# One pass over x: the Gram from four stationary operands per tile, channel sums as a side column, crop groups loaded interleaved

## The chip, the cores and the metric

The kernel runs on the 8 NeuronCores of one Trainium2 chip. Each core takes one image of the batch of eight, with no exchange between cores. Times are device microseconds of the slowest core. The profile is of one execution, on its slowest core.

## The reference, cut to what matters

Two layers are applied to x of shape (8, 128, 128, 256). The change touches only what the first needs: group statistics (`_gn`, 32 groups of 8 channels) and the channel Gram `s`. In the kernel both come from one matrix, S = sum over all 16384 positions of x x^T (256 x 256), and from the channel sums.

```python
def _gn(v, G=32, eps=1e-5):
    g = v.reshape(B_, H_, W_, G, C_ // G)
    m = jnp.mean(g, axis=(1, 2, 4), keepdims=True)
    s = jnp.var(g, axis=(1, 2, 4), keepdims=True)
    return ((g - m) / jnp.sqrt(s + eps)).reshape(v.shape)

def _L0_conv_ref(x, gamma):            # on _gn(x)
    xp = jnp.transpose(x, (0, 3, 2, 1))
    p = xp.reshape(b, c, w * h);  q = jnp.swapaxes(p, 1, 2)
    s = jnp.einsum('bcn,bnd->bcd', p, q)
    m = jax.nn.softmax(s, axis=-1)
    n = jnp.einsum('bnc,bcd->bnd', q, m)
    out = gamma * n_new + xp           # n_new: n laid out as xp

x = x + _L0_conv_ref(_gn(x), L0_conv_gamma)
x = x + _L1_conv_ref(_gn(x), w1, b1, w2, b2)
```

`_L1_conv_ref` takes the covariance of a 48 x 48 crop (rows 40 to 87 both ways), the Newton-Schulz square root of it, two small products and a gate. It comes after all that is changed.

## The kernel before, in words

**The pass over x.** x stays in SBUF (`xs`): partition = row h, then 128 tiles (one per column w) of 256 channels, fp32. Four tiles are a group; there are 32 groups (`GROUPS`). SP issues the loads ahead in the order of `LOADS`, mostly two groups (1 MB) at a time. `CHUNK_ORDER` sets which part of the image a group number means: all chunks outside the crop first, then the six crop chunks, which are groups 20 to 31.

For each group in turn:

- ScalarE copies x to f16, the *heads* (line 393 by way of `copy`), and counts `h_done`.
- VectorE forms x - heads in f16, the *rests* (line 573), and counts `l_done`. For twelve groups (`DVE_SUMS`) it also adds the group to `accd` in fp32 (line 578), for the channel sums. Behind group 28 it folds `accd` to 256 columns (lines 581 and 582).
- TensorE takes per tile the two halves of the heads as stationary operands and adds heads and rests products into the PSUM banks `G0` (512 columns, line 934) and `G1` (384 columns, line 935). The channel sums of the twenty other groups (`PE_SUMS`) are products with 32 columns of ones, in batches of two groups, into the four quadrants of bank `ROW` (line 925). A batch waits for the rests of its second group.

Heads and rests lie in `hl`, a ring of `HL` = 4 groups, except for eight groups (`KEPT`, here 20 to 27), which have places of their own in `kept`. A ring place is free when the Gram of its last group is read (`gram_read`). The last four groups (28 to 31) stay in the ring.

**What becomes of the crop.** The kept groups are transposed by DMA back into `xs` (SP's queue, line 326), each when its rests are ready; then SP issues the loads of the weights (331, 332), later the transposes of other tiles (335) and the stores (342). The four ring groups are transposed on TensorE instead (`r_step`, line 847) and copied by ScalarE. The crop's first product is at line 976.

**Behind the Gram.** ScalarE copies the quadrant sums and `G0` out, VectorE the parts of `G1` (`pieces`, lines 542 to 547). VectorE multiplies the diagonal blocks with the identity (586), TensorE transposes the heads-by-rests blocks (896 to 901) and makes rows of the sums (948 to 950) and of the diagonal (955), and VectorE adds up the matrix (`whole`, 554). From the rows come mean and variance (591 to 606), then the centred matrix and the softmax: `scores`, its maximum (623), the exponential on ScalarE (435).

The list `CHAIN` fixes which transposes (R, T), early output products (E) and staged groups (S) fill TensorE's waits in each later stage. The first, `asm`, holds the transposes of six of the eight pairs of ring tiles. TensorE issues them behind the diagonal's products. After the exponential comes the crop (from 88 us), the square root, the gate, and the output products (line 856), whose results VectorE adds `beta` to and SP stores.

Of the kernel before, what the change touches and what calls it, by code (L numbers as in the profile page):

```python
# [34 lines left out]
CHUNK_ORDER = OTHER_CHUNKS + CROP_CHUNKS  # L35
# [5 lines left out]
KEPT = range(GROUPS - HL - KEEP, GROUPS - HL)  # L41
# [10 lines left out]
DVE_SUMS = (2, 5, 8, 11, 14, 15, 18, 19, 22, 23, 26, 27)  # L52
PE_SUMS = tuple(g for g in range(GROUPS) if g not in DVE_SUMS)
PE_BATCHES = [PE_SUMS[i:i + 2] for i in range(0, len(PE_SUMS), 2)]
FOLD_AFTER = 28
# [80 lines left out]
def build(nc, x, gamma, w1, b1, w2, b2, out):  # L136
# [6 lines left out]
    with ctx:  # L143
# [10 lines left out]
        hl = parts[:, 0:HL * AG * 2 * C].rearrange("p (s t c) -> p s t c", s=HL, t=AG)  # L154
# [59 lines left out]
        A_v = accp[:, 0:KB * (C + 1)].rearrange("p (k c) -> p k c", k=KB)  # L214
        T0m, T1m = (accd[:, i * KB * C:(i + 1) * KB * C].rearrange("p (k c) -> p k c", k=KB) for i in range(2))
# [5 lines left out]
        def bank(name):  # L221
# [34 lines left out]
            "fold_d psum_done psum_read sums gram e0 e1 u0 u1 dgm diag ve r0 dgr0 r0row S Sc stat expo den W wsph wsp SW rows Q "  # L256
# [33 lines left out]
        def half_of(g):  # L290

            return keep[:, g - KEPT[0]] if g in KEPT else hl[:, g % HL]

        def ring_before(g):

            return g - HL - KEEP if g >= KEPT[-1] else g - HL

# [14 lines left out]
        def _(sp):  # L312
# [34 lines left out]
        def _(pool):  # L347
# [5 lines left out]
            g.memset(mask[:, :, :], 1.0)  # L353
            g.memset(nhalf[:, :], -0.5)
# [37 lines left out]
        def _(act):  # L392
# [26 lines left out]
            for gr in range(GROUPS):  # L419
                act.wait_ge(x_in[LOAD_OF[gr]], 16)  # L420
                if gr >= HL and gr not in KEPT:
                    act.wait_ge(gram_read, ring_before(gr) + 1)
                copy(half_of(gr)[:, :, 0:C], group_x(gr)).then_inc(h_done, 1)
# [6 lines left out]
            act.wait_ge(e["fold_d"], 1)  # L430
# [71 lines left out]
        def _(dve):  # L502
# [65 lines left out]
            for gr in range(GROUPS):  # L568
# [4 lines left out]
                tt(half_of(gr)[:, :, C:2 * C], x_g, half_of(gr)[:, :, 0:C], ALU.subtract).then_inc(l_done, 1)  # L573
                if gr in DVE_SUMS:
                    dve.wait_ge(x_in[LOAD_OF[gr]], 16)
                    dve.wait_ge(accd_done, DVE_SUMS.index(gr) + 1)
                    acc = accd[:, :].rearrange("p (t c) -> p t c", t=AG)
                    tt(acc, acc, x_g, ALU.add).then_inc(accd_done, 1)  # L578
                if gr == FOLD_AFTER:
                    dve.wait_ge(accd_done, len(DVE_SUMS) + 1)  # L580
# [3 lines left out]
            pieces("gram", ("e0", "e1", "u0", "u1"))  # L584
            for k in range(KB):
                tt(dgm[:, k], diag_blocks(k), ident2[:, :, :], ALU.mult).then_inc(e["dgm"], 1)

            dve.wait_ge(e["S"], 1)
            link(whole())
# [16 lines left out]
            link(stt(out=shcol[:, :], in0=mcol[:, :], scalar=-float(N), in1=scol[:, :], op0=ALU.mult, op1=ALU.add))  # L606
# [216 lines left out]
        def _(pe):  # L823
# [18 lines left out]
            def r_step(n, i):  # L842
# [3 lines left out]
                for b in range(8):  # L846
                    last = nc.tensor.transpose(ps[:, b * P:(b + 1) * P],
                                               hl[:, gr % HL, 2 * j + b // 4, (b % 4) * P:(b % 4 + 1) * P], ident16[:, :])
# [67 lines left out]
            def unused_products(ps, n):  # L916

                for _ in range(n):
                    mm(ps, ident16[:, :], hl[:, 0, 0, 0:C], start=True, stop=True)

            def channel_sums(batch):

                for gr in batch:
                    for t in range(AG):
                        last = mm(ROW[QUADRANT * t:QUADRANT * (t + 1), :], ones16[:, :], half_of(gr)[:, t, :],
# [212 lines left out]
```

## Time and profile before

| what | value |
|---|---|
| time, median of 3 runs | 220.4 us (218.37 to 220.78) |
| the profiled execution's own time | 219.18 us |
| its span on the slowest core (core 4) | 217.1 us |
| spans of the eight cores | 213.3 to 217.1 us |
| granted TensorE clock, mean of each core | 0.991 to 1.000 |
| busy: TensorE, VectorE, ScalarE, GpSimd | 197.6, 160.6, 94.8, 40.2 us |
| DMA | 47.96 MB, 221 GB/s on average |

The span runs from the first to the last instruction; the 2.1 us between it and the time lie around it. Matmul rows show a modelled end, so the pace of matmuls is read from the distance of their starts. An instruction of VectorE or ScalarE likewise overlaps the next by a little: three in a row of 1.22 us take 3.49 us.

### The profile page before, as it was taken

The page shows a single profiled execution, that of the slowest core. Times are in us where ns is not written, and L with a number is a line of the kernel's source. Part 1 is how long each engine was busy: PE and PEld are TensorE (multiplying, and loading weights), DVE is VectorE, ACT ScalarE, POOL GpSimd, SP SyncE. Part 2 cuts the span into 40 slices and gives each one's busy share as a digit, 9 for nine tenths or more (in the row PEclk, how much of TensorE's full clock was granted, in tenths as well). Part 3 has the DMA queues.
Part 4 walks back from the last instruction along what each step waited for, and adds up shares of the span by engine and source line. Part 5 has one row for each costly group of instructions (what it writes and reads, how often), then busy time and mean ns, then how long its engine had stood idle before and what let it go on. Part 6 is the DMA issues. An engine that isn't in the chain of part 4 may idle for free.

```text
span 217.1 us, 3728 instructions; the slowest of 8 cores (213.3 to 217.1 us)
## 1 busy us (share of the span) xinstructions
PE 197.6 (91%) x1502; PEld 142.1 (65%) x1502; DVE 160.6 (74%) x280; ACT 94.8 (44%) x130; POOL 40.2 (19%) x48
## 2 busy tenths in 40 slices
PE   2598997899999988999998999999999999999980
PEld 2343433344435767764566888899988888888870
DVE  4469768999993997798548566478489999975550
ACT  2446535765721493578833866766750000000000
POOL 3000000000000102100000100000039999993000
PEclk9999999999999999999999999999999999999996
DMA  6999699999999971204851099999979999999994
GB/s 140 250 316 326 209 326 340 335 344 317 241 226 165 234 112 35 60 18 83 165 97 28 8 188 193 125 219 213 181 136 279 378 327 334 355 336 349 346 344 158
DMA packets 63057, 47.96 MB, mean 221 GB/s; under 512 B 55872, under 2 KB 56384, under 8 KB 61376
## 3 DMA queue, kind: packets, MB, share of 16 engines
q1 hardware_dynamic: 61168, 40.90, 75.1%
q10 hardware_dynamic: 1872, 6.82, 9.3%
q8 instruction: 12, 0.20, 0.4%
q14 instruction: 5, 0.04, 0.1%
HBM read 17.30 MB, written 16.78 MB: 157 GB/s over the span
## 4 chain that ended last, share of the span: by engine, by line
PE 56%; DVE 6%; ACT 1%; issue 1%; DVEq 0%
PE TP L856 16%; PE G L856 8%; PE ROW L856 7%; PE X L856 4%; PE G L873 3%; PE MAT L856 3%; PE COL L881 2%; PE X L873 2%; PE G L995 2%; PE COL L976 2%; PE X L976 2%; PE G L996 1%; PE MAT L976 1%; PE ROW L887 1%; PE ROW L984 1%; ACT work L435 1%
## 5 line engine op out<-in xcount | busy, mean ns | idle before, releaser
L934 PE MATMUL G<-parts 128*128 128x512 f16 x96 | 37.4, 390 | 4.8 <-DVE parts L573 4.8
L573 DVE TENSOR_TENSOR parts<-xs,parts 128x1024 f16<-128x1024 f32 x24 | 28.6, 1221 | 10.8 <-ACT parts L393 10.8
L393 ACT ACTIVATE parts<-xs 128x1024 f16<-128x1024 f32 x24 | 24.2, 1049 | 21.9 <-DMA xs<-in_x 21.9
L935 PE MATMUL G<-parts 128*128 128x384 f16 x96 | 31.9, 332 | 0.0
L393 ACT ACTIVATE kept<-xs 128x1024 f16<-128x1024 f32 x26 | 26.9, 1048 | 5.5 <-DMA xs<-in_x 4.7
L521 DVE TENSOR_TENSOR kept<-xs,kept 128x1024 f16<-128x1024 f32 x18 | 21.9, 1223 | 8.4 <-ACT kept L393 8.3
L387 POOL TENSOR_TENSOR xs<-xs,rest 128x512 f32<-128x512 f32 x14 | 17.8, 1273 | 30.5 <-DVE wf L803 30.5
L934 PEld LDWEIGHTS G<-parts 128*128 128x128 f16 x96 | 9.5, 99 | 20.4 <-DVE parts L573 6.8
L856 PE MATMUL TP<-wsp,xs 128*128 128x256 f16 x180 | 21.9, 272 | 0.0
L856 PEld LDWEIGHTS TP<-wsp,xs 128*128 128x128 f16 x180 | 17.6, 100 | 3.2 <-issue 0.4
L856 PE MATMUL G<-wf,xs 128*128 128x256 f16 x156 | 18.2, 273 | 0.0
L389 POOL TENSOR_TENSOR xs<-xs,rest 128x512 f32<-128x512 f32 x14 | 17.8, 1272 | 1.1
L393 ACT ACTIVATE xs<-TP 128x512 f32<-128x512 f32 (+2 forms) x21 | 13.9, 680 | 8.4 <-PE TP L856 5.1
L856 PE MATMUL TP<-wf,xs 128*128 128x256 f16 x144 | 16.7, 273 | 0.0
L856 PEld LDWEIGHTS G<-wf,xs 128*128 128x128 f16 x156 | 15.3, 98 | 1.8
L856 PEld LDWEIGHTS TP<-wf,xs 128*128 128x128 f16 x144 | 14.1, 98 | 1.6
L578 DVE TENSOR_TENSOR rest<-rest,xs 128x1024 f32<-128x1024 f32 x12 | 14.6, 1221 | 0.0
L367 POOL TENSOR_TENSOR r0col<-vecol,nhalf 128x2 f32<-128x2 f32 x1 | 0.7, 711 | 72.8 <-DVE vecol L530 72.8
L935 PEld LDWEIGHTS G<-parts 128*128 128x128 f16 x96 | 9.6, 100 | 5.6 <-issue 0.5
L934 PE MATMUL G<-kept 128*128 128x512 f16 x32 | 12.2, 380 | 0.0
L819 DVE TENSOR_TENSOR xs<-G,rest 128x512 f32<-128x512 f32 x13 | 9.0, 692 | 3.3 <-PE G L856 3.1
L935 PE MATMUL G<-kept 128*128 128x384 f16 x32 | 10.4, 326 | 0.0
(232 smaller groups left out, 326.2 us busy)
## 6 DMA issues: line engine op xcount, KB each, us to landing
xs<-in_x SPq DMA_DIRECT2D x13, 1024.0 KB, 22.5
out<-xs SPq DMA_DIRECT2D x18, 512.0 KB, 8.2
out<-xs ACTq DMA_DIRECT2D x13, 512.0 KB, 9.4
xs<-in_x SPq DMA_DIRECT2D x6, 512.0 KB, 9.4
out<-xs SPq DMA_DIRECT2D x2, 256.0 KB, 4.1
xs<-kept SPq DMA_TRANSPOSE x26, 4.6
kept<-in_L_conv_w SPq DMA_DIRECT2D x16, 16.0 KB, 1.8
kept<-in_L_conv_w SPq DMA_DIRECT2D x1, 256.0 KB, 2.6
```

The source lines that it names most:

```text
L387: g.tensor_tensor(dst, dst, both_rows(alpha), ALU.mult).then_inc(scaled_pool, 1)
L389: g.tensor_tensor(dst, dst, both_rows(beta), ALU.add).then_inc(shifted_pool, 1)
L393: copy = lambda o, i: nc.scalar.activation(o, i, ACT.Copy)
L521: tt(at[:, :, C:2 * C], xs[:, t0:t0 + AG, :], at[:, :, 0:C], ALU.subtract).then_inc(sl_done, 1)
L573: tt(half_of(gr)[:, :, C:2 * C], x_g, half_of(gr)[:, :, 0:C], ALU.subtract).then_inc(l_done, 1)
L578: tt(acc, acc, x_g, ALU.add).then_inc(accd_done, 1)
L819: tt(xs[:, 2 * q:2 * q + 2, :], obanks[i % OBANKS][:, :].rearrange("p (t c) -> p t c", t=2), both_rows(beta), ALU.add).then_inc(late_done, 1)
L856: last = mm(ps[:, t * C:(t + 1) * C], part(k, a)[:, 2 * q + t, :], w[:, k, b, :], start=(j == 0), stop=(j + 1 == len(terms)))
L873: last = [mm(ps[m], lhs[:, k, m * P:(m + 1) * P], rhs[:, k, :], start=(k == 0), stop=(k == KB - 1)) for m in range(KB)]
L934: mm(G0[:, :], h[:, 0:P], h, **io)
L935: last = mm(G1[:, 0:3 * P], h[:, P:C], h[:, P:2 * C], **io)
L976: last = mm(ps, wsp[:, k, w, m * P:(m + 1) * P], part(k, a)[:, CR0 + w0:CR0 + w0 + n, CR0:CR0 + CROP], start=(t == 0), stop=(t + 1 == len( ...
```

## The change

1. **The Gram.** Per tile there are now four stationary operands: the two halves of the heads and the two halves of the rests. The moving operand is the heads alone. The products go to four banks: heads-by-heads to `G0` and `G1`, rests-by-heads to `ROW` and `MAT` (`E_v` when copied out). The matrix is S = G + E + E^T; rests-by-heads is transposed where heads-by-rests was.
2. **Channel sums.** A ring tile is 514 elements wide instead of 512 (`PITCH`), with a column of ones at element 1, right ahead of the heads. The moving operand starts there and has 257 columns, so column 0 of each bank collects channel sums. Kept groups have no such column: they move 256 columns into columns 1 to 256, and their sums are made by VectorE in `accd`, eight groups instead of twelve. Ahead of the last group two fp32 products of one column add `accd` to column 0 of `G0` and `G1`. The quadrant batches, their copy and the three products that summed them are gone.
3. **Order of loads.** The crop chunks are spread: the kept groups are now 16, 17, 20, 21, 22, 23, 26 and 27, and the last four groups are again crop groups in the ring.
4. **Behind the Gram.** The sums per channel are read from column 0 (no row-to-column pass); the row of sums comes from a product with a scaled identity (`dgs`); the diagonal is taken from the finished matrix. ScalarE copies 257 columns of `ROW`, VectorE 257 of `MAT`. ScalarE no longer waits for the fold ahead of `asm`.

```diff
-CHUNK_ORDER = OTHER_CHUNKS + CROP_CHUNKS
+CHUNK_ORDER = OTHER_CHUNKS[:8] + CROP_CHUNKS[:1] + OTHER_CHUNKS[8:9] + CROP_CHUNKS[1:3] + OTHER_CHUNKS[9:] + CROP_CHUNKS[3:]
-KEPT = range(GROUPS - HL - KEEP, GROUPS - HL)
+KEPT = [g for g in range(GROUPS - HL) if GROUP_ORDER[g] * AG // CT in CROP_CHUNKS]
+RING = [g for g in range(GROUPS) if g not in KEPT]
-DVE_SUMS = (2, 5, 8, 11, 14, 15, 18, 19, 22, 23, 26, 27)
-FOLD_AFTER = 28
+PITCH = 2 * C + 2
+FOLD_AFTER = 29
...
+            return keep[:, KEPT.index(g)] if g in KEPT else hl[:, RING.index(g) % HL, :, 2:PITCH]
...
+            g.memset(hl[:, :, :, 1:2], 1.0)
...
             for gr in KEPT:
                 t0 = GROUP_ORDER[gr] * AG
                 sp.wait_ge(l_done, gr + 1)
-                if gr in DVE_SUMS:
-                    sp.wait_ge(accd_done, DVE_SUMS.index(gr) + 2)
+                sp.wait_ge(accd_done, KEPT.index(gr) + 2)
...
-            act.wait_ge(e["psum_done"], 1)
-            copy(accp[:, 0:2 * C], ROW[:, :]).then_inc(e["psum_read"], 1)
             act.wait_ge(e["gram"], 1)
-            copy(e0[:, :], G0[:, :]).then_inc(e["e0"], 1)
+            copy(E_v[:, 0, :], ROW[:, 0:C + 1]).then_inc(e["e0"], 1)
...
+            cp(E_v[:, 1, :], MAT[:, 0:C + 1]).then_inc(e["e1"], 1)
+            dve.wait_ge(e["e0"], 1)
+            dve.wait_ge(e["e1"], 1)
+            for k, first in enumerate((G0, G1)):
+                last = tt(U_v[:, k, :], first[:, 0:C + 1], E_v[:, k, :], ALU.add)
+            link(last)
+            for k in range(KB):
+                last = ts(dgr[:, k, :], ident[:, :], U_v[:, k, 0:1], None, ALU.mult)
+            last.then_inc(e["dgs"], 1)
             dve.wait_ge(e["S"], 1)
+            for k in range(KB):
+                last = tt(Sc[:, k, :], U_v[:, k, 1:C + 1], halves[k][:, 0:C], ALU.add)
+            link(last)
+            for k in range(KB):
+                tt(dgm[:, k, 0, :], Sc[:, k, k * P:(k + 1) * P], ident[:, :], ALU.mult).then_inc(e["dgm"], 1)
             dve.wait_ge(e["sums"], 1)
             v.reduce_sum(gst[:, 0, :], groups(ROW[:, 0:C]), AX.X)
-            for last in row_to_column(scol, ROW[:, 0:C]):
-                link(last)
...
             for gr in range(GROUPS):
                 pe.wait_ge(l_done, gr + 1)
+                if gr == GROUPS - 1:
+                    pe.wait_ge(e["fold_d"], 1)
+                    for k, ps in enumerate((G0, G1)):
+                        mm(ps[:, 0:1], accd[:, k * P:(k + 1) * P], onesf[:, 0:1], start=False, stop=False)
                 for t in range(AG):
-                    mm(G0[:, :], h[:, 0:P], h, **io)
-                    last = mm(G1[:, 0:3 * P], h[:, P:C], h[:, P:2 * C], **io)
+                    half = half_of(gr)[:, t, :]
+                    ones = 0 if gr in KEPT else 1
+                    moving = half[:, 0:C] if gr in KEPT else hl[:, RING.index(gr) % HL, t, 1:2 + C]
+                    for b, ps in enumerate((G0, G1, ROW, MAT)):
+                        last = mm(ps[:, 1 - ones:C + 1], half[:, b * P:(b + 1) * P], moving, **io)
```

TensorE, the start of the Gram (`parts` holds the ring), before: the four tiles of group 0, the batch of sums of groups 0 and 1, group 1.

```order
L934 MATMUL G0<-parts 128x512
L935 MATMUL G1<-parts 128x384
L934 MATMUL G0<-parts 128x512
L935 MATMUL G1<-parts 128x384
L934 MATMUL G0<-parts 128x512
L935 MATMUL G1<-parts 128x384
L934 MATMUL G0<-parts 128x512
L935 MATMUL G1<-parts 128x384
L925 MATMUL ROW<-parts,ones16 32x512 x8
L934 MATMUL G0<-parts 128x512
L935 MATMUL G1<-parts 128x384
```

After:

```order
L946 MATMUL G0<-parts 128x257
L946 MATMUL G1<-parts 128x257
L946 MATMUL ROW<-parts 128x257
L946 MATMUL MAT<-parts 128x257
L946 MATMUL G0<-parts 128x257
L946 MATMUL G1<-parts 128x257
L946 MATMUL ROW<-parts 128x257
L946 MATMUL MAT<-parts 128x257
L946 MATMUL G0<-parts 128x257
L946 MATMUL G1<-parts 128x257
```

Two products per tile have become four, each with its own weights, and no batch stands between the groups.

VectorE in the pass, before, groups 12 to 23. Line 573 forms rests, line 578 adds the group to `rest` (that is `accd`).

```order
L573 TENSOR_TENSOR parts<-xs,parts 128x4x256 x3
L578 TENSOR_TENSOR rest<-rest,xs 128x1024
L573 TENSOR_TENSOR parts<-xs,parts 128x4x256
L578 TENSOR_TENSOR rest<-rest,xs 128x1024
L573 TENSOR_TENSOR parts<-xs,parts 128x4x256 x3
L578 TENSOR_TENSOR rest<-rest,xs 128x1024
L573 TENSOR_TENSOR parts<-xs,parts 128x4x256
L578 TENSOR_TENSOR rest<-rest,xs 128x1024
L573 TENSOR_TENSOR kept<-xs,kept 128x4x256 x3
L578 TENSOR_TENSOR rest<-rest,xs 128x1024
L573 TENSOR_TENSOR kept<-xs,kept 128x4x256
L578 TENSOR_TENSOR rest<-rest,xs 128x1024
```

After, groups 0 to 22 (line 578 forms rests, 582 adds):

```order
L578 TENSOR_TENSOR parts<-xs,parts 128x4x256 x16
L578 TENSOR_TENSOR kept<-xs,kept 128x4x256
L582 TENSOR_TENSOR rest<-rest,xs 128x1024
L578 TENSOR_TENSOR kept<-xs,kept 128x4x256
L582 TENSOR_TENSOR rest<-rest,xs 128x1024
L578 TENSOR_TENSOR parts<-xs,parts 128x4x256 x2
L578 TENSOR_TENSOR kept<-xs,kept 128x4x256
L582 TENSOR_TENSOR rest<-rest,xs 128x1024
L578 TENSOR_TENSOR kept<-xs,kept 128x4x256
L582 TENSOR_TENSOR rest<-rest,xs 128x1024
L578 TENSOR_TENSOR kept<-xs,kept 128x4x256
```

The sixteen groups ahead of group 16 have no sum any more, and each kept group has one behind its rests.

TensorE from the last tile of the Gram to the first transposes of ring pairs, before:

```order
L934 MATMUL G0<-parts 128x512
L935 MATMUL G1<-parts 128x384
L948 MATMUL ROW<-rest,onesf 128x256
L949 MATMUL ROW<-work,share 128x256
L950 MATMUL ROW<-work,share 128x256
L896 MATMUL MAT<-ident,e1 128x128
L897 MATMUL X0<-ident,e1 128x128
L899 MATMUL MAT<-ident,e0 128x128
L901 MATMUL X0<-ident,e0 128x128
L955 MATMUL COL<-dgm,onesf 128x128 x4
L847 MATMUL TP0<-ident16,parts 128x128 x8
```

After:

```order
L946 MATMUL MAT<-parts 128x257
L953 MATMUL MAT<-ident,work 128x128
L953 MATMUL X0<-ident,work 128x128
L956 MATMUL MAT<-ident,work 128x128
L956 MATMUL X0<-ident,work 128x128
L920 MATMUL ROW<-dgr,onesf 128x128 x2
L961 MATMUL COL<-dgm,onesf 128x128 x2
L860 MATMUL TP0<-ident16,parts 128x128 x8
```

The three products of the sums are gone; a scaled identity makes the row (line 920) behind the transposes, and the diagonal takes two products instead of four.

## Rows read from the trace of the kernel before

**Rows 1.** Page, part 2: TensorE's granted clock, 40 slices.

```profile
PEclk9999999999999999999999999999999999999996
```

**Rows 2.** Chain of waits from 88 us: start us, us, engine, output tile, line.

```profile
88.20 1.09 PE X L976 x6
...
142.33 0.79 PE COL L881 x8
...
209.75 1.32 PE G L856 x12
```

**Rows 3.** Timeline of ScalarE: start us, us, instruction [idle before, releaser].

```profile
12.24 1.06 ACT L393 ACTIVATE parts<-xs 128x1024 f16<-128x1024 f32 x1 [0.72 <-DMA xs<-in_x]
...
38.15 2.00 ACT L393 ACTIVATE parts<-xs 128x1024 f16<-128x1024 f32 x2 [1.49 <-DMA xs<-in_x]
...
56.98 3.90 ACT L393 ACTIVATE parts<-xs 128x1024 f16<-128x1024 f32 x4 [1.16 <-DMA xs<-in_x]
```

**Rows 4.** Timeline of VectorE, 35 to 66 us.

```profile
35.75 1.23 DVE L573 TENSOR_TENSOR parts<-xs,parts 128x1024 f16<-128x1024 f32 x1 [0.53 <-ACT parts L393]
...
47.11 3.49 DVE L573 TENSOR_TENSOR kept<-xs,kept 128x1024 f16<-128x1024 f32 x3
50.52 1.22 DVE L578 TENSOR_TENSOR rest<-rest,xs 128x1024 f32<-128x1024 f32 x1
...
61.87 0.69 DVE L581 TENSOR_TENSOR rest<-rest 128x512 f32<-128x512 f32 x1
...
62.94 3.49 DVE L573 TENSOR_TENSOR parts<-xs,parts 128x1024 f16<-128x1024 f32 x3
```

**Rows 5.** Timeline of TensorE at the end of the Gram.

```profile
67.89 0.62 PE L925 MATMUL ROW<-parts,ones 128*32 128x512 f16 x8
68.44 0.39 PE L934 MATMUL G<-parts 128*128 128x512 f16 x1
...
68.83 0.38 PE L934 MATMUL G<-parts 128*128 128x512 f16 x1
...
69.21 0.38 PE L934 MATMUL G<-parts 128*128 128x512 f16 x1
...
69.80 0.33 PE L935 MATMUL G<-parts 128*128 128x384 f16 x1
```

**Rows 6.** Groups by line and form, 120 to 140 us: busy us, mean ns.

```profile
L873 PE MATMUL G<-work,rest 128*128 128x257 f32 x16 | 4.3, 380 | 0.0
L873 PE MATMUL G<-Q,rest 128*128 128x256 f32 x16 | 4.3, 379 | 0.0
```

**Rows 7.** SP's queue: the first kept transpose in the timeline, then line 326.

```profile
48.36 10.96 SPq L326 DMA_TRANSPOSE xs<-kept  x1
...
L326 SPq DMA_TRANSPOSE xs<-kept x8: 2140/2490/10957, 48.4 to 74.7; - x8
...
DMA to landing us min/median/max: 4.4/5.1/13.1
```

**Rows 8.** Timeline of VectorE behind the Gram.

```profile
70.16 0.42 DVE L542 COPY e<-G 128x256 f32<-128x256 f32 x1 [3.73 <-PE G L935]
...
71.96 0.41 DVE L554 TENSOR_TENSOR work<-e,MAT 128x256 f32<-128x256 f32 x1
72.29 0.42 DVE L554 TENSOR_TENSOR work<-e,X 128x256 f32<-128x256 f32 x1
...
73.67 0.42 DVE L596 TENSOR_REDUCE gst<-COL 128x32 f32<-128x256 f32 x1
...
76.20 0.48 DVE L610 TENSOR_SCALAR dgr<-ident,r0col 128x128 f32<-128x128 f32 x2
```

**Rows 9.** Timeline of TensorE: first transposes of ring pairs.

```profile
73.09 1.06 PE L847 MATMUL TP<-ident,parts 128*128 128x128 f16 x16
```

**Rows 10.** Timeline of ScalarE: last ring pairs, and the exponential.

```profile
77.45 1.97 ACT L393 ACTIVATE xs<-TP 128x1024 f16<-128x1024 f16 x2
79.53 0.60 ACT L435 ACTIVATE work<-work,nmx,r0col 128x256 f32<-128x256 f32 x1
```

More of the change, by code:

```diff
@@ L255, in build @@
         e = {n: sem("e_" + n) for n in (
[L256 removed]
+            "fold_d dgs sums gram e0 e1 dgm diag ve r0 dgr0 r0row S Sc stat expo den W wsph wsp SW rows Q "
             "qrow ve1 r1 nb1 srow_ps quarters cov srow c0e c1e cu0 cu1 td tr_ps itr trm sq covS cent A T0 y h1ps hb z zb ez dga alpha q wfh "
@@ L605, in _ @@
             ts(nmcol[:, :], mcol[:, :], -1.0, None, ALU.mult)
-            link(stt(out=shcol[:, :], in0=mcol[:, :], scalar=-float(N), in1=scol[:, :], op0=ALU.mult, op1=ALU.add))
+            link(stt(out=shcol[:, :], in0=mcol[:, :], scalar=-float(N), in1=sums, op0=ALU.mult, op1=ALU.add))
             dve.wait_ge(e["r0"], 1)
@@ L918, in unused_products @@
                 for _ in range(n):
[L919 to L925, printed above, removed]
-                                  start=(gr == PE_SUMS[0]), stop=(gr == PE_SUMS[-1]))
-                return last
+                    mm(ps, ident16[:, :], hl[:, 0, 0, 2:2 + C], start=True, stop=True)
@@ L933, in _ @@
                     io = dict(start=(gr == 0 and t == 0), stop=(gr == GROUPS - 1 and t == AG - 1))
-                    mm(G0[:, :], h[:, 0:P], h, **io)
-                    last = mm(G1[:, 0:3 * P], h[:, P:C], h[:, P:2 * C], **io)
-                for batch in PE_BATCHES:
-                    if gr == batch[0]:
-                        pe.wait_ge(l_done, batch[1] + 1)
-                        sums = channel_sums(batch)
-                        if batch is PE_BATCHES[-1]:
-                            sums.then_inc(e["psum_done"], 1)
-                        else:
-                            last = sums
@@ L952, in _ @@
-            pe.wait_ge(e["dgm"], 2)
+                    for b, ps in enumerate((G0, G1, ROW, MAT)):
+                        last = mm(ps[:, 1 - ones:C + 1], half[:, b * P:(b + 1) * P], moving, **io)
+                last.then_inc(gram_read if gr + 1 < GROUPS else e["gram"], 1)
+            top, low = halves
+            tr = nc.tensor.transpose
+            pe.wait_ge(e["e1"], 1)
+            for m, ps in enumerate((top, low)):
+                tr(ps[:, P:C], E_v[:, 1, 1 + m * P:1 + (m + 1) * P], ident[:, :])
@@ L953, in _ @@
+            pe.wait_ge(e["e0"], 1)
+            for m, ps in enumerate((top, low)):
+                last = tr(ps[:, 0:P], E_v[:, 0, 1 + m * P:1 + (m + 1) * P], ident[:, :])
+            last.then_inc(e["S"], 1)
+            row_from_diagonal("dgs", ROW[:, 0:C], "sums")
             for k in range(KB):
-                for a in range(2):
-                    last = mm(COL[:, C + k * P:C + (k + 1) * P], onesf[:, :], dgm[:, k, a, :], start=(a == 0), stop=(a == 1))
+                pe.wait_ge(e["dgm"], k + 1)
+                last = mm(COL[:, C + k * P:C + (k + 1) * P], onesf[:, :], dgm[:, k, 0, :], start=True, stop=True)
```

38 lines of the change are left out of this document (15 added, 23 removed).

## The prediction

> **What bounds the kernel now.** I read the slices of the page first, for the clock: granted at full speed until the last slice [rows 1]. Then the chain of waits [rows 2]. From 88.20 us on it is TensorE's almost without a break, so whatever delays TensorE's arrival there by 1 us delays the end by 1 us. Everything the change touches lies before that point, in the pass over x (0 to 70 us) and the statistics behind it (70 to 80 us).
>
> The pass is a pipeline of 32 groups: load, ScalarE heads, VectorE rests, TensorE Gram. In the ScalarE timeline [rows 3] the reader sees the loads' pace: the pair of groups 16 and 17 starts when its load lands at 38.15 us and groups 28 and 29 at 56.98 us, so 18.83 us for 12 groups, 1.57 us each. In VectorE's [rows 4], two facts. One operation on a group, rest or sum, takes a slot of (50.52 - 47.11) / 3 = 1.137 us. And VectorE stops waiting at 35.75 us, at group 14: from there it runs without a gap until 66.4 us (18 rests, 8 sums and the fold: 26 x 1.137 + 1.07 = 30.6). The fold is 62.94 - 61.87 = 1.07 us. In TensorE's [rows 5] a tile (512 and 384 columns) takes 69.21 - 68.83 = 0.38 us, a group 1.51 us, a batch of channel sums 68.44 - 67.89 = 0.55 us, and the last Gram product starts at 69.80 us and gives way at 69.96 us. So TensorE ends 3.6 us behind VectorE; both bind, in turn.
>
> **The Gram's columns.** Removed: 896 columns per tile and ten batches of sums, in all 32 x 1.51 + 10 x 0.55 = 53.8 us. Added: 16 products of 257 columns per group (256 for kept ones). No row of before has f16 products of 257 columns from a start at an odd element. The nearest is 12 products of 256 columns, each with its own weight load, in 1.31 us [rows 2], 0.109 us each, weight loads covered. I take 0.1095 us: 1.752 us a group, 56.1 us in all. TensorE thus gets 2.3 us more work, not less. The bounds: 0.107 us (256 columns at 2.4 GHz with nothing between; nothing in the trace is quicker) and 0.216 us, if reading from an odd element halves the rate (257 columns at 1.2 GHz). I stay at the low end, since fp32 products of 257 columns, whose second operand row starts 4 bytes past an 8-byte step, take 380 ns against 379 for 256 [rows 6]. That row says nothing of a 2-byte step, nor of a stationary operand 4 bytes in.
>
> **VectorE's sums.** Twelve become eight, but where they lie counts. The four of groups 2, 5, 8 and 11 and those of 14, 15, 18, 19 go; 16, 17, 20, 21 come. In the first third VectorE waits for data anyway, so four of them save nothing. In the busy stretch, before has 8 sums (14, 15, 18, 19, 22, 23, 26, 27) and after also has 8, all from group 16 on. After, VectorE is through with group 15 at 38.0 us and idles until the heads of 16 are there: 38.15 + 1.06 (one ScalarE copy [rows 3]) = 39.2 us. From there it has 16 rests, 8 sums, and the fold: 24 x 1.137 + 1.07 = 28.4, end 67.6 us. **That is 1.2 us later than before**, although a third of the sums are gone.
>
> **TensorE against it.** I replayed the pipeline group by group: ScalarE starts a group when it has landed and the last copy is out (3.90 / 4 = 0.975 us), VectorE when the heads are there (1.137 us, ready 0.085 us after), TensorE when the rests are ready plus 0.07 us; ring groups also wait for the Gram four ring groups back. The landing times are those of ScalarE's waits. Applied to before, it gives a Gram end of 70.1 us against 69.96 in the trace. Applied to after: group 24 starts at 56.4 us when its rests are ready, and from there TensorE is itself the bound: 56.4 + 8 x 1.752 = 70.4 us. Added on that path are two fp32 products of one column (the kept groups' sums), 0.4 us by eight passes of such in 0.79 us, two passes a product [rows 2]. The fold is done before, at 65.4 us, so its wait costs nothing. The Gram ends at 70.8 or 70.9 us: **+0.9 us**.
>
> Ring waits don't bind, by the same replay: group 18 reuses group 12's place, free since 35.9 us. ScalarE ahead of group 28 waits for group 18's Gram, 46.8 us. The memset of ones on GpSimd is behind idle time (TensorE's first group starts at 9 us).
>
> **Kept groups earlier.** They are transposed by DMA behind SP's queue. All loads are issued by 32 us, so no load is queued behind a new wait on SP; the eight transposes, the weights and later stores are. The first transpose of before was issued at 48.36 us, needed 10.96 us to issue and 13.1 us to land [rows 7]: it stood behind the loads, while the landings kept their pace (3.14 us a pair over all of rows 3). After, it would be issued at 41.5 us, when group 16's sum is done, and stand there too. The eight then go at 2.5 us each as before, so they finish when they did before, near 80 us (the eighth was issued at 74.7 us, and 5.1 us is the median to landing), and their reader, the crop product at 88.20 us [rows 2], doesn't wait. The interleaving is worth 0 us; without that cover it would be up to 7 us of either sign (48.4 - 41.5 us, first issue to first issue).
>
> **The statistics.** Before, VectorE starts on the Gram at 70.16 us and reaches the reduction of the squares' row at 73.67 us, 3.51 us later [rows 8]. After, counted from its start: copy of 257 columns 0.42; two additions at 0.33 apart and 0.42 long, with a 0.04 link, to 1.21; two scaled identities (0.48 for two, [rows 8]), next issue at 1.65; two additions to 2.40; two diagonal products to 2.90; then the two fp32 products of the diagonal on TensorE, to 3.4. The reduction starts at about 3.45: -0.06 us: ten operations stand ahead of it in both, the two row-to-column passes having gone and the two scaled identities come, and the diagonal now stands behind the whole matrix instead of ahead of it. TensorE pays for that: its transposes of ring pairs begin behind the diagonal's products, before at 73.09 - 70.16 = 2.93 us [rows 9], after at about 3.24. ScalarE copies those pairs in six slots that ended at 77.45 + 1.97 = 79.42 us, and the exponential starts at 79.53 [rows 10]: 0.1 us of slack. So 0.31 us late comes through as 0.23 us. After the exponential both kernels issue the same.
>
> **Sum.** +0.9 (Gram) +0.2 (statistics) = +1.1 us. The profiled execution took 219.18 us (217.1 span, 2.1 around it), so 220.3 us; the median of the three runs, 220.4, lies 1.2 above that execution, and on it I forecast **221.5 us**, 0.5% slower, which counts as no change: within 1% (2.2 us) a measurement here hardly tells.
>
> **Rivals.**
> *The odd start costs (slower).* Were ring products to stream from the odd element at a lower rate, TensorE is the bound, and each further nanosecond per product is soon worth 0.36 us. By the same replay 0.117 us adds 1.1 us, from which point it is slower by over 1%; 0.125 us gives 225.6; halving gives about 272. For it: no row shows such a read. Against it: rows 6, and no row where a start mattered. Chance 0.09.
>
> *The clock gives way (slower).* The granted clock is full through 100 us of gapless products of 256 columns [rows 1, 2], with all eight cores at 0.991 or more; the new Gram is the same kind of work. Were TensorE at its lower level of 1.2 GHz through the whole Gram, a product would take 0.214 us and the time would be that of halving, 272 us; for a part of it, in proportion. Chance 0.02. The Trainium skill, "TensorE: Matmul & The Clock Gate", Part 1, Seeing it yourself, says to budget an all-core kernel of dense products at 13/16 of the full clock. By that rule a product would take 0.135 us, the Gram would end at 80.0 us and the kernel take about 230.7 us; the trace disagrees, since its own dense stretch ran at the full clock.
>
> *Transposes get among the loads (slower).* From 41.5 to 57 us five or so are issued. If they took turns with the loads, five times 2.5 us would delay the last landing by up to 12.5 us, and the last groups have 4 us of slack in the replay (heads at 58.0, VectorE at 62.0), so up to +8.5: 230. The 10.96 us of rows 7 speaks against it. It decides by more than 1% from the second or third transpose that gets ahead. Chance 0.05.
>
> *A longer tail behind the Gram.* The new chain crosses between VectorE and TensorE three times (heads-by-rest blocks, sums, diagonal). If each crossing costs 0.4 us more than I gave, 222.7. Chance 0.12.
>
> *Less work wins (faster).* If VectorE never held TensorE up, TensorE would run on from group 12 (34.1 us): 20 x 1.752 + 0.4 = 35.4, end 69.5 us, 0.4 us sooner than before. With the tail at no cost that is 220.0 us. For 218.2 or less, products would have to be quicker than any in the trace, or landings earlier. Chance 0.14, of which 0.05 over 1%.
>
> *The side column does nothing of note.* It costs 384 x 0.4 ns = 0.16 us and replaces 5.5 us; it does what it says, but the four-way Gram takes that back. That is inside the forecast.
>
> **Chances and range.** Forecast (219.8 to 222.6) 0.58. Faster by over 1%: 0.05. Within 1%: 0.58, 0.09 of less work winning and 0.06 of the longer tail's small end: 0.73. Slower: the rest of the tail 0.06 with 0.09, 0.02 and 0.05: 0.22. The range from 219.2 to 225.5 us leaves out 0.06 below and the large prices above (some 0.1).
>
> **What would show it.** In the profile after: products of 257 columns every 0.1095 us; VectorE without a gap from 39.2 to 67.6 us; TensorE's last group ending near 70.9; the first transpose issued near 41.5 and landing near 61; the exponential 9.6 us behind the Gram. I am wrong if the products' pace is above 0.117 us, if landings after 42 us spread beyond 3.2 us, or if TensorE has gaps after 88 us.

## The result and the profile after

The changed kernel took 223.25 us (median of 4 runs, 221.67 to 226.3), the kernel before 219.38 us on the same chip: ratio 1.018, 95% interval 1.0117 to 1.0243. Run again in more rounds it took 220.35 us, ratio **1.0122 (1.0059 to 1.0185)**, while the kernel before against itself gave 1.0001 (0.9962 to 1.004). So the change makes the kernel 1.2% slower by the longer measurement and 1.8% by the first; both intervals lie above 1. In some executions of either kernel some cores have a mean granted clock of only 0.82 to 0.87 and the time is near 240 us; the ratios given here leave these out, but some medians below do not.

The execution profiled after the change took 226.3 us (span 224.2 on core 2). The granted clock, to be set beside [rows 1]:

```profile
PEclk9979998899999999999999999999999999999997
```

Two dips, at slices 3 and 7 to 8. ScalarE's timeline shows what lies ahead of the second, to be set beside [rows 3] (start, us, instruction, idle before and its releaser):

```profile
25.71 2.00 ACT L401 ACTIVATE parts<-xs 128x1024 f16<-128x1024 f32 x2 [0.48 <-DMA xs<-in_x]
35.02 2.00 ACT L401 ACTIVATE parts<-xs 128x1024 f16<-128x1024 f32 x2 [7.30 <-DMA xs<-in_x]
39.65 2.00 ACT L401 ACTIVATE parts<-xs 128x1024 f16<-128x1024 f32 x2 [2.62 <-DMA xs<-in_x]
43.20 2.00 ACT L401 ACTIVATE kept<-xs 128x1024 f16<-128x1024 f32 x2 [1.55 <-DMA xs<-in_x]
```

Group 12 landed 9.3 us behind group 10 on this core (4.4 us on the mean of the cores of before). TensorE's timeline behind that gap:

```profile
37.39 0.56 PE L946 MATMUL G<-parts 128*128 128x257 f16 x2 [4.52 <-DVE parts L578]
...
39.03 0.64 PE L946 MATMUL G<-parts 128*128 128x257 f16 x2
...
39.89 0.64 PE L946 MATMUL G<-parts 128*128 128x257 f16 x2
...
41.27 0.39 PE L946 MATMUL G<-parts 128*128 128x257 f16 x2
...
41.71 0.39 PE L946 MATMUL G<-parts 128*128 128x257 f16 x2
```

A tile is four products. At 39.03 it takes 0.86 us, 0.215 us a product (the level of 1.2 GHz), from 41.27 on 0.44 us, 0.11 us a product (2.4 GHz). The granted clock was 0.50 from 38 to 40 us and 1.00 from 41 us on. So behind the idle 4.52 us one group, four tiles in 3.4 us, ran at half the pace. That is one core of one execution; the gap's average counts below. VectorE's timeline on the same core, for [rows 4] and [rows 8]:

```profile
44.28 1.23 DVE L578 TENSOR_TENSOR kept<-xs,kept 128x1024 f16<-128x1024 f32 x1 [1.19 <-ACT kept L401]
45.43 1.22 DVE L582 TENSOR_TENSOR rest<-rest,xs 128x1024 f32<-128x1024 f32 x1
...
69.27 0.68 DVE L585 TENSOR_TENSOR rest<-rest 128x512 f32<-128x512 f32 x1
...
70.33 2.35 DVE L578 TENSOR_TENSOR parts<-xs,parts 128x1024 f16<-128x1024 f32 x2
76.20 0.43 DVE L589 COPY work<-MAT 128x257 f32<-128x257 f32 x1 [3.51 <-PE MAT L946]
...
77.52 0.48 DVE L597 TENSOR_SCALAR dgr<-ident,work 128x128 f32<-128x128 f32 x2
...
79.79 0.42 DVE L609 TENSOR_REDUCE gst<-COL 128x32 f32<-128x256 f32 x1 [0.27 <-PE COL L961]
```

From the rests of group 16 at 44.28 us VectorE runs without a gap to 72.68 us, 28.4 us, and starts on the Gram 3.52 us after that. TensorE at the end of the Gram, for [rows 5] and [rows 9], and SP's first kept transpose (core 0) and ScalarE's exponential, for [rows 7] and [rows 10]:

```profile
73.86 0.50 PE L939 MATMUL G<-onesf,rest 128*128 128x1 f32 x4
74.23 0.38 PE L946 MATMUL G<-parts 128*128 128x257 f16 x2
...
75.88 0.28 PE L946 MATMUL MAT<-parts 128*128 128x257 f16 x1
...
79.59 0.61 PE L860 MATMUL TP<-ident,parts 128*128 128x128 f16 x8
```

```profile
L333 SPq DMA_TRANSPOSE xs<-kept x8: 1871/2638/19269, 40.3 to 77.2; - x8
```

```profile
83.93 1.97 ACT L401 ACTIVATE xs<-TP 128x1024 f16<-128x1024 f16 x2
85.74 0.64 ACT L440 ACTIVATE work<-work,nmx,r0col 128x256 f32<-128x256 f32 x1
```

The chain that ended last, for [rows 2] (start, us, what), is TensorE's from 106 us to the end. From 94 to 106 us it runs through VectorE's work on the crop, as it does in before_again, and TensorE then waits only 0.4 us for it:

```profile
107.21 1.09 PE MAT L982 x6
...
145.28 1.31 PE ROW L869 x12
...
216.13 1.32 PE G L869 x12
```

**Where the time is.** One core's landings differ between executions by more than the change moves, so I compare means over the eight cores of one execution each. Columns, us: start of the heads of group 12; VectorE's first copy of the Gram less that start; from that copy to the exponential; from there to VectorE's last addition of the output; from that addition's end to the span's end (the drain); span.

| kernel | heads 12 | to the copy | to the exponential | to the last addition | drain | span |
|---|---|---|---|---|---|---|
| before | 30.24 | 38.60 | 9.36 | 132.3 | 4.79 | 215.3 |
| before_again | 29.49 | 38.57 | 9.37 | 132.3 | 4.25 | 213.9 |
| after | 31.13 | 39.75 | 9.63 | 132.5 | 6.13 | 219.1 |
| after_again | 29.77 | 39.51 | 9.71 | 132.5 | 5.06 | 216.5 |
| after_old_order | 29.98 | 41.12 | 9.73 | 132.4 | 5.03 | 218.3 |
| after_no_sums | 30.10 | 38.66 | 9.79 | 132.3 | 4.28 | 215.1 |
| before_new_order | 29.61 | 38.66 | 9.36 | 132.3 | 4.68 | 214.6 |
| after_kept_early | 29.31 | 42.48 | 9.72 | 132.4 | 6.14 | 220.1 |
| before_small_last | 27.91 | 38.68 | 9.37 | 132.3 | 4.95 | 213.2 |
| after_small_last | 27.69 | 40.06 | 9.54 | 132.5 | 6.05 | 215.8 |
| after_warm_tail | 29.71 | 39.65 | 9.54 | 132.5 | 4.94 | 216.3 |
| after_both | 27.99 | 40.15 | 9.54 | 132.5 | 4.52 | 214.7 |
| before_fetch_shift | 29.35 | 38.85 | 9.36 | 132.3 | 4.47 | 214.3 |

From before_again to after_again the mean span grows by 2.56 us: landings 0.28, the Gram 0.94, up to the exponential 0.34, up to the last addition 0.2, the drain 0.81. Two of these are less firm than they look. The profiles of the kernel before have mean drains of 4.25 to 4.95 us, those of the changed kernel and its variants below 4.28 to 6.14. And counted from the heads of group 16 instead of 12, the copy is 0.75 us later in both pairs of profiles, so 0.2 to 0.4 us of the Gram's term are landings between the two.

### The profile page after: what moved, and what is told of

Same layout as the page of the kernel before. It is cut to its first block, busy times and chain, and to the rows that moved or that the text cites. A ratio compares the mean times of both kernels' runs of the same rounds, so it can differ in the third digit from the quotient of the medians.

```text
span 224.2 us, 4060 instructions; the slowest of 8 cores (216.3 to 224.2 us)
## 1 busy us (share of the span) xinstructions
PE 201.2 (90%) x1676; PEld 167.4 (75%) x1676; DVE 156.1 (70%) x274; ACT 93.9 (42%) x129; POOL 40.3 (18%) x49
## 4 chain that ended last, share of the span: by engine, by line
PE 57%; DVE 15%; DMA 12%; SPq 6%; ACT 4%; issue 2%; POOL 0%; DVEq 0%; ACTq 0%
PE TP L869 14%; DMA xs<-in_x 12%; PE G L869 8%; PE ROW L869 7%; SPq L322 5%; PE X L869 4%; PE G L946 3%; DVE rest L582 3%; PE G L886 3%; PE MAT L869 3%; ACT xs L401 2%; PE COL L894 2%; DVE kept L578 2%; PE X L886 2%; DVE parts L697 2%
## 5 line engine op out<-in xcount | busy, mean ns | idle before, releaser
L946 PE MATMUL G<-parts 128*128 128x257 f16 x192 | 39.1, 287 | 7.8 <-DVE parts L578 7.7
L946 PE MATMUL MAT<-parts 128*128 128x257 f16 x96 | 27.6, 287 | 0.0
L946 PE MATMUL ROW<-parts 128*128 128x257 f16 x96 | 27.6, 287 | 0.0
L946 PE MATMUL G<-kept 128*128 128x256 f16 x64 | 12.3, 274 | 0.1
L946 PEld LDWEIGHTS ROW<-parts 128*128 128x128 f16 x96 | 9.8, 102 | 1.7
L946 PEld LDWEIGHTS MAT<-parts 128*128 128x128 f16 x96 | 9.8, 102 | 1.6
```

The source lines that it names most:

```text
L946: last = mm(ps[:, 1 - ones:C + 1], half[:, b * P:(b + 1) * P], moving, **io)
```

## The experiments

**Both kernels again.** No edit.

> The kernel before once more, for a second set of eight cores: ratio 1.00. It says how far landings (group 12 at 28.7 to 31.8 us, group 16 at 35.1 to 38.1 us), the copy of the Gram (67.7 to 70.2 us) and the drain (3.7 to 6.1 us) differ from run to run. If one core shows a landing gap of 9 us here too, the gap of the changed kernel's core 2 is not the change's (against theory B).

> The changed kernel once more, for an undisturbed profile. Theory A (VectorE's stack: the sums now lie all behind group 16, so VectorE ends 28.4 us after the heads of group 16): on every core VectorE's last rests end 29.5 us after the landing of group 16, the Gram is copied 3.5 us after that, and the exponential starts 9.55 us after the copy, against 9.36 before; with landings of group 16 as before (mean 36.6 us) the copy comes at 69.6 to 70.1, 1.3 us later than before, and the kernel takes 1.5 us more, ratio 1.007. Theory B (landings: the new order or the earlier transposes delay the loads): group 16 lands at 38 us or later on most cores and the ratio stays at 1.018. Theory C (stores: the end is set by the stores' drain, which grew): the drain behind the last addition is 1 us longer than before on most cores.

Measured: 217.87 us (ratio 1.0001, given above) and 220.35 us (1.0122). The loss repeats without the long gap of core 2: there group 12's heads start at 29.8 us on average. So the gap is a part of the first result, not the cause of the loss.

**The Gram: sums left out.** The eight additions of kept groups to `accd` are gone, and with them the waits on them ahead of the fold and of SP's transposes. The kernel leaves out the channel sums of these groups; the fold stays.

```diff
-                if gr in KEPT:
-                    dve.wait_ge(accd_done, KEPT.index(gr) + 1)
-                    acc = accd[:, :].rearrange("p (t c) -> p t c", t=AG)
-                    tt(acc, acc, x_g, ALU.add).then_inc(accd_done, 1)
...
```

> The changed kernel without VectorE's eight sums of the kept groups (their channel sums are left out of the statistics; everything else is issued as it was). Theory A: VectorE no longer holds TensorE up; TensorE itself bounds from group 12 on, and the replay gives a Gram end 1.1 us earlier, so 1.1 us below the changed kernel and about level with the kernel before. If VectorE's stack were the whole loss: 3.9 us below the changed kernel. If TensorE alone is the bound: the same time as the changed kernel.

Measured: 220.16 us, ratio 1.0109 (1.0046 to 1.0171). VectorE's timeline (core 1) shows it waiting for TensorE now:

```profile
62.75 2.35 DVE L577 TENSOR_TENSOR parts<-xs,parts 128x1024 f16<-128x1024 f32 x2
70.99 0.42 DVE L584 COPY work<-MAT 128x257 f32<-128x257 f32 x1 [5.88 <-PE MAT L941]
```

The copy comes 38.66 us behind group 12, as before: VectorE's sums behind group 16 carry 0.85 us of the Gram's +0.94, and TensorE with four stationary operands alone costs next to nothing there. The ratio doesn't show that 0.85 us (0.4%): it is nearly the changed kernel's, and its interval is 1.2% wide. The finding rests on the eight cores of one profile.

**The Gram: order of loads.** The changed kernel with the old order; the kernel before with the new one; and the changed kernel with the kept groups at 4 to 11.

```diff
-CHUNK_ORDER = OTHER_CHUNKS[:8] + CROP_CHUNKS[:1] + OTHER_CHUNKS[8:9] + CROP_CHUNKS[1:3] + OTHER_CHUNKS[9:] + CROP_CHUNKS[3:]
+CHUNK_ORDER = OTHER_CHUNKS + CROP_CHUNKS                                          # after_old_order
+CHUNK_ORDER = OTHER_CHUNKS[:2] + CROP_CHUNKS[:4] + OTHER_CHUNKS[2:] + CROP_CHUNKS[4:]   # after_kept_early
```

> The changed kernel with the old order of chunks: kept groups 20 to 27 again, whose eight sums lie behind each other. Theory A: VectorE's stretch from group 20 has 12 rests, 8 sums and the fold, 23.8 us after the heads of group 20, ending 1.4 us later than with the new order; the Gram ends 1.1 us later, time 1.1 us above the changed kernel. Theory B (the order disturbs the landings): landings as before, and 2 us below the changed kernel. If the order is indifferent: the same time.

> The kernel before, with its own Gram, sums and statistics, but the crop chunks spread as in the change. Theory A: VectorE has the same sums at the same group numbers, so nothing moves but the first kept transposes' issue (48 to 40 us), which is behind the loads and not waited for: ratio 1.00. If the order or the earlier transposes disturb the loads or the later transposes: the copy of the Gram minus the landing of group 12 stays at 38.6 us, but landings come later, or the drain grows by 0.8 us as in the changed kernel.

> The changed kernel with the kept groups at 4 to 11, so that their eight sums lie where VectorE waits for landings. The replay gives VectorE's end 0.8 us earlier than in the changed kernel, but TensorE held up at groups 5 to 12 by the sums (each pair of groups then needs 4.6 us of VectorE against 3.15 us of landing), and a Gram end 1.0 us later: time 1 us above the changed kernel. If only the stack behind group 16 counted: 1 us below it.

Measured: after_old_order 223.82 us, 1.0255 (1.0177 to 1.0333); before_new_order 218.1 us, 1.0005 (0.9959 to 1.0051); after_kept_early 241.79 us median, 1.0259 (1.0165 to 1.0353). In the kernel before, the order is worth nothing. In the changed kernel it saves 1.6 us of Gram (41.12 against 39.51, some 0.4 us of it from landings that were later between groups 12 and 20): with all eight sums at groups 20 to 27, VectorE needs 24.9 us behind group 20's heads, and those land at 42.9 us. Kept groups at 4 to 11 are worse still, 42.48, three us above the changed kernel where one was expected. There VectorE gives 2.27 us to each of eight groups in a row, TensorE falls behind and then sets the pace through the ring. ScalarE's timeline (core 6):

```profile
38.08 1.06 ACT L401 ACTIVATE parts<-xs 128x1024 f16<-128x1024 f32 x1 [3.55 <-PE MAT L946]
39.85 1.06 ACT L401 ACTIVATE parts<-xs 128x1024 f16<-128x1024 f32 x1 [0.71 <-PE MAT L946]
```

A group every 1.77 us is 16 products of 0.1106 us. Here TensorE is the bound from 36 us on, and eight sums in a row are not free ahead of group 12 either.

**The landings: small loads last.** `b1c`, `b2c` and `gam`, three small transfers issued behind the eighth load, go behind the last, in either kernel.

```diff
-                if i == 7:
+                if i == len(LOADS) - 1:
```

> The kernel before with its three small loads (two biases, gamma) issued behind the last load of x instead of behind the eighth. In every profile so far groups 12 and 13 land 4.4 us or more behind groups 10 and 11, where the other pairs follow in 3.15 us. If the small loads make that gap: it closes, group 12 lands 1.2 us earlier, the Gram is copied 1.0 to 1.2 us earlier and the kernel is 1 us quicker. If the gap is the queue's own: nothing changes.

> The same move in the changed kernel, whose gap is longer on average (4.8 to 5.5 us in four profiles of its kind, with single cores at 6 to 9 us) than in the kernel before (4.4). If the small loads make the gap and the changed kernel suffers more from it: landings become alike, the copy comes 1.5 us earlier, and its distance to the kernel before with the same move falls to 1 us in the Gram, about 2 us in all. If the long gaps come from something else: they stay.

Measured: the kernel before 216.49 us, **0.9934 (0.9894 to 0.9974)**; the changed kernel 241.78 us median, 1.0094 (1.0011 to 1.0178). ScalarE's timeline, first of after_again, then of before_small_last (core 6 in both), groups 10 and 12:

```profile
24.96 2.00 ACT L401 ACTIVATE parts<-xs 128x1024 f16<-128x1024 f32 x2 [0.47 <-DMA xs<-in_x]
30.96 2.00 ACT L401 ACTIVATE parts<-xs 128x1024 f16<-128x1024 f32 x2 [3.99 <-DMA xs<-in_x]
```

```profile
25.97 2.01 ACT L393 ACTIVATE parts<-xs 128x1024 f16<-128x1024 f32 x2 [1.96 <-DMA xs<-in_x]
28.43 2.01 ACT L393 ACTIVATE parts<-xs 128x1024 f16<-128x1024 f32 x2 [0.46 <-DMA xs<-in_x]
```

The gap between groups 10 and 12 shrinks from 4.4 to 2.5 us on the mean (4.8 to 2.9 in the changed kernel), and the copy comes 1.5 us earlier. These transfers are the cause of the long gap, in both kernels; it lengthened on single cores of the changed one, and why it does so there stays open. The kernel before with this edit beats both. With landings even, the changed kernel's copy is 1.38 us further behind group 12 (40.06 against 38.68).

**The tail: unused products in TensorE's waits.** Why do some cores reach the exponential 10.0 to 10.5 us behind the copy, and others 9.54? TensorE in after_again, first core 7 (late), then core 0, by stretches (stretch, length, busy, clock, DMA):

```profile
71.00:73.00 2.00, 1.73 (x12) 1.66 (x12) 1.19 (x5) 0.00 (x0) 0.00 (x0) 0.57 1.09 203
73.00:75.00 2.00, 2.00 (x24) 2.00 (x22) 1.79 (x10) 1.55 (x2) 0.71 (x1) 0.58 1.09 206
```

```profile
71.00:73.00 2.00, 1.60 (x15) 1.40 (x16) 1.70 (x7) 0.00 (x0) 0.00 (x0) 1.00 1.13 210
73.00:75.00 2.00, 2.00 (x37) 1.89 (x34) 1.79 (x9) 1.63 (x2) 0.43 (x1) 1.00 1.12 202
```

The third number from the right is the granted clock: 0.57 and 0.58 against 1.00. Ahead of it TensorE's timeline on core 7 has the waits of the new chain:

```profile
68.91 0.33 PE L953 MATMUL MAT<-ident,work 128*128 128x128 f32 x1 [0.52 <-DVE work L589]
...
70.29 0.71 PE L920 MATMUL ROW<-dgr,onesf 128*128 128x128 f32 x4 [0.72 <-DVE dgr L597]
71.28 1.22 PE L961 MATMUL COL<-dgm,onesf 128*128 128x128 f32 x4 [0.28 <-DVE dgm L604]
72.29 1.91 PE L860 MATMUL TP<-ident,parts 128*128 128x128 f16 x16
```

The diagonal's products take 1.22 us instead of 0.71, sixteen transposes 1.91 instead of 1.06. The test fills these waits:

```diff
+            unused_products(COL[:, 0:C], 4)
             pe.wait_ge(e["e1"], 1)
...
+            unused_products(COL[:, 0:C], 6)
             row_from_diagonal("dgs", ROW[:, 0:C], "sums")
+            unused_products(COL[:, 0:C], 2)
```

> The changed kernel with twelve products into a bank that nobody reads, put into TensorE's three waits behind the Gram: four ahead of the wait for the copy of rests-by-heads, six ahead of the scaled identities, two ahead of the diagonal. At 0.107 us each they fit the gaps of 0.52, 0.72 and 0.27 us seen in the changed kernel's trace. Theory (the gaps let TensorE's clock fall on some cores, granted 0.50 to 0.65 at 71 to 75 us, which stretches the statistics there by 0.5 to 0.9 us): the exponential stands 9.5 to 9.6 us behind VectorE's copy on all eight cores, none above 9.7, and the mean over the cores falls from 9.63 and 9.71 to about 9.55; the time falls by 0.1 to 0.5 us against the changed kernel, ratio about 1.010. Rival (the late cores come from something else, as DMA or the queue of instructions): again one to three cores at 10.0 to 10.5. Second rival (the fillers cost): all cores at 9.7 or more, since they end behind what they wait for.

Measured: 219.85 us, ratio 1.0054 (1.0025 to 1.0082), and 9.54 or 9.55 us to the exponential on all eight cores. On core 7 the same products now run at full pace:

```profile
70.62 0.82 PE L932 MATMUL COL<-parts,ident 128*128 128x256 f16 x6
71.51 0.71 PE L920 MATMUL ROW<-dgr,onesf 128*128 128x128 f32 x4
...
72.49 0.71 PE L964 MATMUL COL<-dgm,onesf 128*128 128x128 f32 x4
73.04 1.06 PE L860 MATMUL TP<-ident,parts 128*128 128x128 f16 x16
```

That the low clock is what makes those cores late is read from the traces: the same products take longer where it is low. That TensorE's idle waits bring it about is likely but not shown. With the unused products none of the sixteen cores of two profiles was late (after_warm_tail and after_both), without them ten of 48 in the six profiles of the changed kernel and its variants (after_fetch_shift aside); but in one of these six, after_small_last, all eight cores kept 9.54 or 9.55 us without any filler, so eight good cores can also be luck. The mean gain is only 0.17 us of 9.71, so the drop from 1.0122 to 1.0054 is more than this explains; the intervals overlap, and the two were not run together.

**Both edits on the changed kernel.** Small loads last, and the unused products.

> The changed kernel with the small loads behind the last load of x, and with the twelve unused products in TensorE's waits behind the Gram. If the landings, the Gram and the clock in the tail are all that the change is about, VectorE's copy comes at 67.7 us on average of the cores (66.6 in the kernel before with the small loads last), the exponential 9.55 us behind it (9.37), and what is then left against the kernel before is the drain of the stores: time 218.5 to 219.5 us, ratio 1.002 to 1.007, and 1.2 to 1.8 us over the kernel before with the small loads last. Were it at 0.998 or below, the Gram's lateness would not reach the end; at 1.012 or above, the landings would not be part of the loss.

Measured: 218.39 us, ratio **1.0005 (0.9966 to 1.0043)**. The copy came at 68.14 us, 0.4 later than expected, the drain at 4.52 us was shorter. The changed kernel is level with the kernel before, and still behind the kernel before with the same loads last (0.9934): its copy is 1.55 us later.

**The drain: moving the fetches of instructions.** The drain of 5.06 us against 4.25 has no cause in the output's code, which is the same. One thing did move: TensorE has more instructions, and each block of 16 KB on the DMA queue for instructions is fetched at other times (core 0: 147.2, 162.8, 176.9 us against 150.4, 164.8, 181.3; the one at 147.2 took 2.17 us instead of 0.88). The test moves them in both kernels:

```diff
-WARM_UP = 24
+WARM_UP = 48
```

> The kernel before with 48 warm-up products on TensorE instead of 24. They run while TensorE waits for the first group, so they cost nothing, but they put 48 more instructions ahead of all others, and so each later fetch of TensorE's instructions (16 KB at a time) comes about 2.5 us earlier among the output products, as it does in the changed kernel (147.2 and 176.9 us there, 150.4 and 181.3 before). Theory (the longer drain behind the last addition comes from where those fetches fall): the drain grows from 4.3 to 4.8 us to 5.0 or more, the first store comes 2.7 us or more behind the first late addition instead of 2.03, ratio 1.002 to 1.005. Rival (the drain depends on the output's start in other ways, as the pace of the loads or which transposes are done by then): drain 4.3 to 4.8 us, first store at 2.03 us, ratio 0.999 to 1.001.

> The changed kernel with 48 warm-up products instead of 24: the fetches of TensorE's instructions fall some 2.5 us earlier again. If their places set the drain, the first store's distance of 2.75 us or the drain of 5.06 and 6.13 us moves by 0.5 us or more, of either sign. Rival: both stay (first store 2.7 to 2.8 us, drain 5.0 to 6.1), and the time stays at the changed kernel's, ratio 1.012.

Measured: before_fetch_shift 238.6 us median, without a ratio; its profiled execution took 218.25 us. There the fetches fall at 147.2, 162.1 and 175.3 us on core 0, nearly where the changed kernel has them, the one at 147.2 took 0.96 us, the drain is 4.47 us and the first store 2.03 us behind the first late addition. The theory falls: the places alone don't do it. after_fetch_shift, 241.0 us median, says nothing of the drain, since another thing happened (core 0, by stretches; TensorE's busy time, granted clock, DMA):

```profile
10.00:13.00 3.00, 3.00 (x29) 1.00 1.06 336
13.00:14.00 1.00, 1.00 (x11) 0.96 0.91 295
14.00:40.00 26.00, 25.20 (x189) 0.81 0.97 327
40.00:170.00 130.00, 127.73 (x859) 0.81 0.63 130
175.00:180.00 5.00, 5.00 (x47) 0.96 0.48 91
180.00:230.00 50.00, 50.00 (x461) 1.00 0.99 317
```

The clock was granted at 0.81 from 14 us to past 170 us, on all eight cores, and a product of the Gram took 0.133 us (76.34 to 76.87 us for four). The traces on record show one more thing ahead of the stores, SP's last DMA transpose and its first store, first in before_again, then in after_again (core 0):

```profile
158.21 2.77 SPq L335 DMA_TRANSPOSE xs<-kept  x1
161.89 0.37 SPq L342 DMA_DIRECT2D out<-xs  x1
```

```profile
160.38 4.01 SPq L342 DMA_TRANSPOSE xs<-kept  x1
164.83 0.37 SPq L349 DMA_DIRECT2D out<-xs  x1
```

The last transpose takes 4.01 us to issue instead of 2.77, and the first store, behind it in SP's order, comes 2.74 us after the first late addition. In all forty cores of the five profiles of the kernel before that distance is 2.03 us, in the changed kernel as it stands 2.67 to 3.12. So the stores start up to 1.1 us late, and that may be what lengthens the drain. It isn't shown: the kernel before with small loads last drained in 4.95 us with the store at 2.03, and after_no_sums in 4.28 with it at 2.35. What stays open is the cause of the longer drain, and of the longer issue.

## Why the prediction was right or wrong, point by point

The forecast of 221.5 us was 1.1 us, 0.5%, over before, with 0.73 on no change. Measured was 1.2% (0.6 to 1.9%), and 1.8% at first: the sign of the forecast, but over twice its size, on the side that had 0.22.

- **Pace of the products: right.** 0.1106 us from the odd start (0.4425 us for four), 0.110 for kept groups; 0.1095 was taken, from 1.31 us for twelve where the row shown in [rows 2] has 1.32. The rival of the odd start is out.
- **VectorE's sums: right, and the core of the change.** VectorE is busy without a gap for 28.4 us behind the heads of group 16, as worked out; it begins and ends 5.1 us later than forecast because group 16 landed that much later on this core. Gram +0.9 forecast, +0.94 measured (+1.15 in the first profile; +0.75 in both when counted from group 16), and 0.85 less without the sums. The rival of less work winning did not come about: without the sums the copy was level with before (38.66 us behind group 12), not sooner.
- **Order of loads: right that the transposes gain nothing, incomplete for the rest.** The first was issued at 40.3 us, took 19.3 us to issue and at most 24.1 us to land (forecast: 41.5 us, landing near 61), its reader did not wait, and before_new_order is at 1.0005. But the order decides where the sums lie, 1.6 us; the forecast saw that only as a cost.
- **Statistics: right where the clock holds, short where it falls.** +0.2 forecast, +0.17 where it holds, +0.34 on the mean of after_again. Three crossings leave TensorE idle for 0.52, 0.72 and 0.28 us, and on some cores (two of eight in after_again, none in the kernels before) the clock falls to about half and adds 0.5 to 0.9 us. The rival of a longer tail had the crossings, at 0.4 us each, but named no cause; the rival of the clock looked only at dense work and not at these waits.
- **Landings: the step that failed in the profiled execution.** They were taken as those of one core of one profile, [rows 3]. The gap ahead of group 12 varies from core to core, 4.4 us on average before and 4.8 in after_again, 9.3 us on core 2 of the first profile, and behind a 4.52 us wait there TensorE ran at half the pace for 3.4 us. The prediction's sign of being wrong, landings after 42 us more than 3.2 us apart, separates nothing: core 2 of that profile has 3.33 us at most, and cores of the kernel before have up to 3.84.
- **"After the exponential both kernels issue the same": true of the order, not of the time.** The last addition is 0.2 us later, and the drain 0.8 to 1.3 us longer in the changed kernel as it stands. The sum had no term for either: "issue the same" was taken as "take the same". The missing 0.8 us of drain is nearly as large as the Gram's term, and its cause stays open. Most of the 0.2 us is one wait of VectorE, ahead of the diagonal that TensorE then waits for (after_again, core 0):

```profile
116.04 0.43 DVE L718 CUSTOM_DVE_ANT_0 dgm<-e,ident 128x256 f32<-128x256 f32 x1 [0.18 <-DVE e L552]
```

It is 0.18 to 0.20 us on every core of every profile of the changed kernel that has the sums, and 0.03 us in the kernel before. Why is open.
- **The clock at 13/16.** Under "The clock gives way" the prediction said that the trace disagrees. It does for the changed kernel as it stands, whose cores have a mean of 0.989 and more in after_again. The Trainium skill, "TensorE: Matmul & The Clock Gate", Part 1, Seeing it yourself, gives 13/16, which is 0.8125; the trace of after_fetch_shift agrees with that level, at 0.81. The rival did not come about here, but it lies nearer than a chance of 0.02 made it look. The 230.7 us also priced the Gram alone: with the clock at 0.81 the profiled execution of after_fetch_shift took 240.55 us, since the stretch from the exponential to the last addition grew as well, from 132.5 to 145.7 us.

## What to carry to other kernels

Where loads, VectorE and TensorE take turns at binding, count work behind the last point at which each waits: with a third fewer sums the Gram ended 0.94 us later, 0.85 us of it from the ones left, which all lay there. Take landings as a spread over cores and executions, and look at what small transfers sit between the large ones; moving three of them gained 0.7%, where the rewrite lost 1.2%. A chain that crosses engines more often should be priced with TensorE's clock in its waits; with a few unused products in them it held on all sixteen cores profiled. And where an engine's code is unchanged, its time can still move: leave a term for it.

## What the runs showed of the hardware

- A moving operand that starts at an odd 2-byte element with 257 columns streams at 0.1106 us, against 0.110 for 256 from an aligned start.
- TensorE's clock fell to about half behind waits of only 0.52, 0.72 and 0.28 us within 3 us, on ten of 48 cores in six profiles and not on the others with the same waits; with twelve unused products it was 1.00 there on all sixteen cores of two profiles.
- Three transfers of 0.5 to 1 KB among 1 MB loads hold up the next large one by about 1.9 us (the gap of 4.4 us against 2.5 without them).
- In the profiled execution of after_fetch_shift the clock was granted at 0.81 on all eight cores from about 14 us on; it came back to 1.00 by 180 us, though TensorE was busy without a gap there. What brings it about isn't shown; the 48 warm-up products alone don't, since before_fetch_shift, profiled with as many, had a mean of 0.989 and more.
- The drain is 3.3 to 3.7 us on cores of odd number and 4.7 to 5.8 us on those of even number in before_again (3.9 to 4.5 and 5.6 to 6.4 in after_again), for the same stores.
